# First attention's values in two halves by queries, and the late loads of the output stage after the last turn's sums

### What is the reference?

```python
q, k, v = (proj(w_q), proj(w_k), proj(w_v))          # per head: 1024 x 16
scores = jnp.einsum('bhqd,bhkd->bhqk', q, k) / jnp.sqrt(jnp.float32(D_K))
attn = jax.nn.softmax(scores, axis=-1)
out = jnp.einsum('bhqk,bhkd->bhqd', attn, v)
return jnp.einsum('bse,oe->bso', out.transpose(0, 2, 1, 3).reshape(B, S, HIDDEN), w_o)
# x = x + _layernorm(_L0_attn_ref(_layernorm(x)))
# x = x + _layernorm(_L0_ffn_ref(_layernorm(x)))      gated, 1376 wide
# then a causal attention with ALiBi and one key/value head, and an adapter as feed-forward part
```

### What was edited?

In the first attention the values of the step before are made in two parts by queries: columns 0 to 255 between the second and the third key product, columns 256 to 511 after all scores, as before. The first step of a turn keeps one part, and so does the whole causal attention. The output tile's piece that is sent within a step goes to the same middle place. At the end of each attention GpSimd waits for the last turn's sums to arrive before it sends the rest of x, now in two transfers with a semaphore each; the follower's first weights are sent at tile 6 instead of right then. VectorE inverts the last sums one tile later, and the adapter takes its weights at tiles 11, 13, 14 (before: 9, 11, 13).

```diff
--- before.py
+++ after.py
@@ -877,8 +877,8 @@
                     divide(last - 5 + (i - first_of[last] - 1) // 2)
             divide(last - 1)
             pool.wait_ge(pv_done, len(steps))
+            pool.wait_ge(s_moved, 16 * TURNS)
             out.load_rest(pool)
-            nxt.load_first(pool)
             for t in range(tiles_ahead, NT):
                 out.tile_root(pool, t)
                 if t == tiles_ahead + 4:
@@ -1008,7 +1008,7 @@
                     out.tile_shift(dve, t - 1)
                 if t + 2 < NT:
                     out.tile_low(dve, t + 2)
-                if t == tiles_ahead + 1:
+                if t == tiles_ahead + 2:
                     invert(last)
                 nxt.vector_tile(dve, t, out)
             out.tile_shift(dve, NT - 1)
@@ -1060,18 +1060,29 @@
                 pe.matmul(st_ps[0:UNITS, n % n_st, 0:P], maxes[:, t % 2, :], ident[:, :],
                           start=True, stop=True).then_inc(st_made, 1)
 
-            def values(i):
+            def values(i, a, b):
+
                 it, half, kt, first, _ = steps[i]
                 t = 2 * it + half
                 if i == first_of[t] and half == 0:
                     pe.wait_ge(v_set, it + 2)
                 if kt == 0 and t:
                     pe.wait_ge(o_out, t)
-                pe.wait_ge(st_used, max(exps_of[i]) + 1)
+                if a == first:
+                    pe.wait_ge(st_used, max(exps_of[i]) + 1)
                 for h in range(GH):
-                    ins = pe.matmul(o_ps[32 * h:32 * h + 32, first:HALF], vone[:, it % 2, kt, h % vh, :],
-                                    probs[:, (i % ring) * GH + h, first:HALF], start=kt == 0, stop=i + 1 == first_of[t + 1])
-                ins.then_inc(pv_done, 1)
+                    ins = pe.matmul(o_ps[32 * h:32 * h + 32, a:b], vone[:, it % 2, kt, h % vh, :],
+                                    probs[:, (i % ring) * GH + h, a:b], start=kt == 0, stop=b == HALF and i + 1 == first_of[t + 1])
+                if b == HALF:
+                    ins.then_inc(pv_done, 1)
+
+            def value_parts(i):
+
+
+                it, half, kt, first, _ = steps[i]
+                if first or i == first_of[2 * it + half] or causal:
+                    return [(first, HALF)]
+                return [(0, HALF // 2), (HALF // 2, HALF)]
 
             pe.wait_ge(const_loaded, 16 * len(constants))
             proj.tensor(pe)
@@ -1097,24 +1108,32 @@
                 if i == tiles_at:
                     pe.wait_ge(maxed, len(units))
                 tile, odd = divmod(i - tiles_at, 2)
-                keys, tile = 0, tile if 0 <= tile < tiles_ahead else None
-                for kind, *which in step_order(i):
+                tile = tile if 0 <= tile < tiles_ahead else None
+                order = step_order(i)
+                middle = next(n for n, item in enumerate(order) if item[0] == "key" and sum(
+                    o[0] == "key" for o in order[:n]) == 2)
+                if middle and order[middle - 1][0] == "row" and order[middle - 1][2] == 0:
+                    middle -= 1
+                parts = value_parts(i - 1) if i else []
+                for n, (kind, *which) in enumerate(order):
+                    if n == middle:
+                        if len(parts) == 2:
+                            values(i - 1, *parts.pop(0))
+                        if tile is not None:
+                            out.tile_piece(pe, tile, 2 * odd, s_ps)
                     if kind == "row":
                         row_scores(*which)
                     elif kind == "key":
                         key_scores(i, *which)
-                        keys += 1
-                        if keys == 2 and tile is not None:
-                            out.tile_piece(pe, tile, 2 * odd, s_ps)
                     else:
                         mask_keys(i, *which)
-                if i:
-                    values(i - 1)
+                for part in parts:
+                    values(i - 1, *part)
                 if tile is not None:
                     out.tile_piece(pe, tile, 2 * odd + 1, s_ps)
                 for t in turn_after.get(i, ()):
                     turn_max(t)
-            values(len(steps) - 1)
+            values(len(steps) - 1, steps[-1][3], HALF)
             for t in range(tiles_ahead, NT):
                 for c in range(DC):
                     out.tile_piece(pe, t, c, s_ps)
@@ -1149,14 +1168,16 @@
         self.rstd = sb(f"yrstd{tag}", [P, 4], F32)
         self.shift = sb(f"yshift{tag}", [P, 4], F32)
         self.yn = sb(f"yn{tag}", [P, 2, D], F32)
-        self.x_first, self.x_loaded, self.high_out, self.ready, self.made = (sems(n) for n in (
-            "x_first_loaded", "x_loaded", "ohT_ready", "oT_ready", "y_made"))
+        self.x_first, self.x_loaded, self.x_last, self.high_out, self.ready, self.made = (sems(n) for n in (
+            "x_first_loaded", "x_loaded", "x_last_loaded", "ohT_ready", "oT_ready", "y_made"))
         self.summed, self.meaned, self.padded, self.rooted, self.shifted, self.normed, self.added = (sems(n) for n in (
             "y_stats", "y_mean", "y_var_eps", "y_rstd", "y_shift", "y_normed", "x_added"))
 
     def x_in(self, t):
 
-        return (self.x_first, 16 * (t + 1)) if t < self.SLOTS else (self.x_loaded, 16)
+        if t < self.SLOTS:
+            return self.x_first, 16 * (t + 1)
+        return (self.x_loaded if t < NT - TB else self.x_last), 16
 
     def tile(self, t):
         return self.xt[:, t, :] if t < self.SLOTS else self.xu[:, t - self.SLOTS, :]
@@ -1172,8 +1193,9 @@
         engine.dma_start(self.tile(t), self.x[P * t:P * (t + 1), :]).then_inc(self.x_first, 16)
 
     def load_rest(self, engine):
-        engine.dma_start(self.xu[:, :, :], self.x[P * self.SLOTS:, :].rearrange("(t p) d -> p t d", p=P)
-                         ).then_inc(self.x_loaded, 16)
+        for nb, landed in ((NB // 2, self.x_loaded), (NB // 2 + 1, self.x_last)):
+            engine.dma_start(self.block(nb), self.x[BLK * nb:BLK * (nb + 1), :].rearrange("(t p) d -> p t d", p=P)
+                             ).then_inc(landed, 16)
 
     def tile_piece(self, pe, t, c, y_ps):
 
@@ -1293,20 +1315,22 @@
             self.shifts(dve)
         if t in (8, 10):
             norm_low(dve, self.n, 0, range(t - 8, t - 6))
-        if t in (9, 11, 13):
-            self.weights_low(dve, (t - 9) // 2)
+        if t in self.weights_at:
+            self.weights_low(dve, self.weights_at.index(t))
 
     def gpsimd_tile(self, pool, t, out):
         if t == 4:
             self.root(pool, out)
+        if t == 6:
+            self.load_first(pool)
 
     def scalar_tile(self, act, t, out):
         if t in (6, 7):
             self.norm_tiles(act, range(2 * t - 12, 2 * t - 10), out)
         if t in (8, 10):
             norm_high(act, self.n, 0, range(t - 8, t - 6))
-        if t in (9, 11, 13):
-            self.weights_high(act, (t - 9) // 2)
+        if t in self.weights_at:
+            self.weights_high(act, self.weights_at.index(t))
 
     def tensor_tile(self, pe, t):
         if t in (7, 9):
@@ -1315,6 +1339,7 @@
 
 class Gated(Follower):
 
+    weights_at = 9, 11, 13
 
     def __init__(self, probs_sb, fixed_sb, slack_sb, turn_sb, late_sb, weights_sb, rest_sb, sems, tag, banks, out, x, x_out,
                  ident, gate_w, gate_s, up_w, up_s, down_w, down_s):
@@ -1580,6 +1605,7 @@
 
 class Adapter(Follower):
 
+    weights_at = 11, 13, 14
 
     def __init__(self, probs_sb, fixed_sb, slack_sb, turn_sb, late_sb, weights_sb, rest_sb, sems, tag, banks, out, x, x_out,
                  ident, w_ap, b_ap, a_ap, bm_ap, p_ap):
```

### What does the profiler show before the change?

One profiled execution on the slowest core, in us unless ns is written; L12 is line 12 of the kernel. 1 busy time (PEld: TensorE's weight loads), 2 busy tenths in 40 slices (PEclk: granted clock), 3 DMA queues, 4 the chain that ended last, 5 costly groups with the idle time before them and its releaser, 6 DMA issues. The chain is left out here.

```text
span 2059.7 us, 31844 instructions
## 1 busy us (share of the span) xinstructions
PE 1906.8 (93%) x11664; PEld 1079.1 (52%) x11664; DVE 1405.4 (68%) x2438; ACT 1161.7 (56%) x2422; POOL 233.2 (11%) x284
## 2 busy tenths in 40 slices
PE   6999999999999999989999999399999999999784
PEld 4875333333333333368888888264444444444563
DVE  5346999999998999465334231567777777773677
ACT  3223878888887888744222221124777777776443
POOL 0000000110000000250011010100001110003513
PEclk9999999999999999999999999699999999999998
DMA  6592454435444451143010100463534543431201
GB/s 210 159 194 77 69 83 86 77 70 88 75 74 64 77 84 37 39 139 111 1 41 1 42 21 0 138 172 81 96 100 85 103 86 75 87 70 44 78 21 61
DMA packets 124572, 165.60 MB, mean 80 GB/s; under 512 B 49364, under 2 KB 59988, under 8 KB 124272
## 3 DMA queue, kind: packets, MB, share of 16 engines
q1 hardware_dynamic: 120080, 148.64, 33.0%
q0 software_dynamic: 4336, 14.93, 2.3%
HBM read 104.92 MB, written 58.06 MB: 79 GB/s over the span
## 5 line engine op out<-in xcount | busy, mean ns | idle before, releaser
L961 DVE TENSOR_REDUCE maxesB<-banksB 128x1 f32<-128x1024 f32 x512 | 601.6, 1215 | 86.7 <-PE banksB L1028 86.7
L911 ACT ACTIVATE probsB<-banksB 128x512 f32<-128x512 f32 x1024 | 529.6, 602 | 128.4 <-PE banksB L1039 128.2
L958 DVE CUSTOM_DVE_ANT_0 junkG<-banksG,rampG 128x896 bf16<-128x896 f32 (+7 forms) x512 | 367.7, 755 | 100.5 <-PE banksG L1028 94.7
L1039 PE MATMUL banksB<-q_stackB,k_stackB 50*128 50x512 f32 x1024 | 403.5, 471 | 4.4 <-ACT probsB L911 2.1
L911 ACT ACTIVATE probsG<-banksG 128x512 f32<-128x512 f32 (+3 forms) x768 | 326.0, 492 | 117.2 <-PE banksG L1050 65.7
L1028 PE MATMUL banksB<-k_stackB,q_stackB 48*128 48x512 f32 x1024 | 344.6, 442 | 4.0
L1039 PEld LDWEIGHTS banksB<-q_stackB,k_stackB 50*128 50x128 f32 x1024 | 166.8, 184 | 265.0 <-ACT probsB L911 231.3
L1039 PE MATMUL banksG<-q_stackG,k_stackG 54*128 54x512 f32 (+3 forms) x768 | 258.8, 413 | 22.0 <-ACT probsG L911 16.5
L1072 PE MATMUL banksB<-probsB,v_onesB 128*32 128x512 f32 x2048 | 274.2, 608 | 0.0
L1028 PE MATMUL banksG<-k_stackG,q_stackG 52*128 52x512 f32 (+3 forms) x768 | 247.9, 408 | 8.7 <-DVE maxesG L958 8.3
L1028 PEld LDWEIGHTS banksB<-k_stackB,q_stackB 48*128 48x128 f32 x1024 | 153.9, 185 | 86.0 <-DVE maxesB L961 75.1
(11 more groups left out here) (296 smaller groups left out, 2785.0 us busy)
## 6 DMA issues: line engine op xcount, KB each, us to landing
q_stackB<-q_parts SPq DMA_DIRECT2D x96, 128.0 KB
k_stackB<-k_parts SPq DMA_DIRECT2D x96, 128.0 KB
q_stackG<-q_parts SPq DMA_DIRECT2D x96, 128.0 KB
q_parts<-partsA SPq DMA_DIRECT2D x16, 512.0 KB, 4.0
k_parts<-partsA SPq DMA_DIRECT2D x16, 512.0 KB, 2.8
turns<-o_copyB SPq DMA_DIRECT2D x32, 256.0 KB, 2.2
q_parts<-partsF SPq DMA_DIRECT2D x16, 512.0 KB, 2.8
turns<-o_copyG SPq DMA_DIRECT2D x32, 256.0 KB, 3.1
```

The lines of the kernel that those rows point to most:

```text
L911: act.activation(probs[:, (i % ring) * GH + h, first:HALF], st_ps[:, n % n_st, first:HALF], ACT.Exp).then_inc(st_used, 1)
L958: dve.tensor_tensor_reduce(junk[:, n % JUNK, 0:width], scores, ramp[:, SEQ - width:SEQ], 1.0, LOWEST, ALU.add, ALU.max, out).then_inc(maxe ...
L961: dve.reduce_max(out, scores, AX.X).then_inc(maxed, 1)
L1039: ins = pe.matmul(st_ps[:, n % n_st, first:HALF], kst[at, it % 3, h % kh, kt * P:(kt + 1) * P], qst[at, it % 3, half, h % GS, first:HALF], ...
```

### How fast was the old version?

| | before |
|---|---|
| time, median of 3 (lowest, highest) | 2067.3 us (2067.06, 2076.23) |
| profiled execution: time, span | 2061.47 us, 2059.7 us |
| TensorE busy | 1906.8 us (93%) |
| TensorE weight loads | 1079.1 us (52%) |
| VectorE busy | 1405.4 us (68%) |
| ScalarE busy | 1161.7 us (56%) |
| GpSimd busy | 233.2 us (11%) |
| stretch 400 to 800 us (first attention): TensorE, VectorE, ScalarE busy | 396.17, 366.48, 321.11 us |
| granted TensorE clock in that stretch | 1.00 |

### What did the forecast say?

A loop of waits set the first attention's pace, 2.60 us a step; after the change VectorE would bound it at 2.46 us. 2067.3 - 28 (first attention), with 0 for the output stage, gives 2039 us, 8 chances in 10 between 2020 and 2064.

### Faster or slower?

Faster: a run takes 1.2% less time than it did.

The changed kernel takes 2047.36 us (median of 8 runs, 2032.99 to 2056.76), the kernel before in the same comparison 2067.93 us (8 runs, 2065.69 to 2079.77): a ratio of 0.9882, 95% interval 0.9854 to 0.9911. That is 1.2% or some 20 us faster; 28 us were forecast, and the time lies in the range.

What follows compares the result with a forecast made beforehand.

Steps and rivals of the forecast that it cites:

- 28 us were forecast: First attention, 256 steps: moving half the values saves 0.11 us per step, 28 us; at most 0.17 us, 43 us.
- the range: Whole kernel: 8 chances in 10 that the time lies between 2020 and 2064 us.
- The loop of waits: First attention: exponential 0.52, wait and key product 0.55, values and next key product 1.53, 2.60 us; change removes about 0.45.
- VectorE then bounds: First attention after the change: VectorE's reductions, copies and reciprocals set the pace, 2.46 us per step against 2.63 now.
- A second start costs 0.1 us: First attention, TensorE: starting the values a second time in a split step adds an estimated 0.1 us.
- TensorE's need: First attention, split step: 1.17 us of values and some 1.25 of scores, 2.4 us, close to VectorE's bound.
- the forecast: Whole kernel: 2039 us, from 2067.3 less 28 us; faster 0.77, within half a per cent 0.13, slower 0.10.
- the later loads and the later inversion: Output stage: GpSimd's new wait before its root of tile 4 against VectorE's 4.4 us wait; 0, within 4 us.

### Why was the prediction right, and where its steps failed?

**The main cause.** The change makes the kernel 1.2% faster (2047.4 against 2067.9 us, ratio 0.9882) mainly because, in seven of a turn's eight steps, half of the products with the values now stands in a wait that TensorE had anyway. The loop of waits (exponential, key product, a 1.00 us block of values, key product) was broken, ScalarE's idle time per step fell from 0.54 to 0.15 us, and an undisturbed turn of eight steps from 21.02 to 20.05 us. With the values whole again and all else as changed, the turn was 21.02 us and the time 2058.8 us, only 0.3% under before (2064.9 us beside it), so the split carries most of the gain. With the same two halves both behind the scores the turn was 21.06 us; with the whole block moved ahead of the third key product it was 21.90 us and the kernel 0.8% slower than before. It takes the half, and the place.

**The loop, as forecast.** The prediction read from one step's timeline that the loop and no engine set the pace, and that half a block would leave it. The kernels with both halves last and with the whole block moved bear that out: the products to be made were the same, and the turn followed the place and the size of the block.

**The size of that term, right for another reason.** 0.11 us per step or 28 us was forecast. Over the 29 turns in which all of it works, 0.97 us each are 28 us. Two of the steps behind the number were wrong, and that it came out all the same is in part luck:

- "VectorE then bounds" was wrong, and is the step that failed. With VectorE's reductions cut to half their width the turn stayed at 20.05 us (one run) while VectorE stood idle for 211 of 500 us. The limit is TensorE's sequence, as its timeline shows it: two pairs of score products (0.66 us) and half the values (0.57 us), twice, 2.46 us. The prediction had put TensorE's need at 1.17 us of values and 1.25 us of scores, 2.42 us; they are 1.14 and 1.32 us. VectorE's 2.46 us lay as near only by coincidence.
- "A second start costs 0.1 us" named the wrong thing. Two halves back to back took 1.07 us, as one block does. The cost comes with going from one kind of product to another: separated by scores, each half holds TensorE for 0.57 us, 1.14 for both against 1.00. The Trainium skill, in "TensorE: Matmul & The Clock Gate", "Step-by-step: what each phase is for", says that in a stream of products the draining of one overlaps the filling of the next; the two halves back to back agree (1.07 us). The halves with scores between them cost 0.14 us more; whether that is draining left exposed, no run shows.

**What was left out: the gain was partly given back.** In the profiled run the first attention became only 5.6 us shorter (last copy of a turn's output at 867.8 against 873.4 us). The 28 us went thus:

- 10.8 us were lost before the first copy (224.5 against 213.6 us): TensorE ran at half clock for 30.7 us at the start, against 6.8 us before. In a second trace of the same kernel that stretch was 3.4 us and the first copy came at 213.1 us, so this loss differs between executions of one kernel, and no run shows the change to be its cause.
- 11.5 us were lost in turns that took more than 20.05 us (13.3 us in 29 turns, against 1.9 us before, counted from 21.02). TensorE reaches the start of a turn earlier, but the turn's row maxima come by DMA no sooner: from their transposition on TensorE (the products with `ident`) to the product that waits for them it was 7.2 us in the changed kernel and 6.6 us before, in the turns shown here. TensorE stood 8.5 us in all for them from 200 to 850 us (the longest 2.60 and 1.87 us), before 1.4 us.

Timeline of TensorE in the kernel before:

```profile
647.10 0.38 PE L1060 MATMUL banksB<-ident,maxesB 128*16 128x128 f32 x2
...
653.71 0.50 PE L1039 MATMUL banksB<-q_stackB,k_stackB 50*128 50x512 f32 x1 [1.01 <-DMA q_stackB<-mpartsB]
```

And in the changed kernel:

```profile
477.58 0.38 PE L1060 MATMUL banksB<-ident,maxesB 128*16 128x128 f32 x2
...
482.26 0.64 PE L1074 MATMUL banksB<-probsB,v_onesB 128*32 128x256 f32 x8
484.77 0.49 PE L1039 MATMUL banksB<-q_stackB,k_stackB 50*128 50x512 f32 x1 [1.87 <-DMA q_stackB<-mpartsB]
...
485.50 1.08 PE L1074 MATMUL banksB<-probsB,v_onesB 128*32 128x256 f32 x8
...
487.67 1.08 PE L1074 MATMUL banksB<-probsB,v_onesB 128*32 128x256 f32 x8
```

And the same kernel's busy time, granted clock (third column from the end), DMA share and GB/s by stretches:

```profile
190.00:222.00 32.00, 32.00 (x173) 10.45 (x174) 18.41 (x16) 17.23 (x35) 1.06 (x2) 0.53 0.20 35
...
482.00:485.00 3.00, 1.13 (x14) 0.39 (x12) 1.59 (x2) 1.09 (x2) 0.00 (x0) 1.00 0.62 188
485.00:489.00 4.00, 4.00 (x26) 1.26 (x26) 2.45 (x3) 2.17 (x4) 0.09 (x1) 0.57 0.21 62
489.00:495.00 6.00, 6.00 (x54) 2.10 (x50) 5.90 (x7) 4.96 (x10) 1.04 (x2) 1.00 0.14 44
```

After 1.87 us without work the half block takes 1.08 us instead of 0.64 (485.50, 487.67): the clock has fallen to 1.2 GHz for 3.4 us. In three traces with split steps (the changed kernel twice, and the one with whole first turns) all eight falls between 230 and 850 us came 0 to 2 us after such a wait had ended, and those waits were 1.5 to 2.6 us long; their waits of 1.3 us and less had no fall behind them. The kernel before and the three with whole values or both halves last had one or two waits for the maxima there, of 1.0 us at most, and no fall; the one with half-width reductions, split but with waits of at most 1.1 us, had no fall either and its first to last copy took 636.8 us against 643.4. So a shorter step has a price: the wait itself and, behind it, the clock. That the wait causes the fall is what the order in the traces says; no run took the wait away alone. The Trainium skill, in the same page under "HAM oscillation — how this bites in real kernels", describes this sequence, a wait for a DMA between blocks of products and the next block at half rate. The traces here agree in the sequence; the waits drawn there are about 3 to 5 us long, and here 1.5 to 2.6 us went before a fall.

The mean clocks of the runs point the same way without showing it. The changed kernel's was 0.9717 in both sets of runs, that of before 0.977 (19 runs) and 0.976 (11 runs); at 1.9 us for each 0.001, this is 8 to 10 us. But the kernel that keeps its values whole in the first two turns only had 0.9765 (6 runs), no lower than before, with four falls behind waits in its trace. And a run's clock is also set elsewhere: ahead of the second attention and at its start TensorE stood at half clock in two stretches, 41 us together in four of the eight traces and 61 us in the other four, with whole values as well as with split ones. The changed kernel's times follow its clock, from 2033.0 us at 0.978 to 2056.8 us at 0.966; what moves the clock from run to run was not separated. At 0.978 the changed kernel takes 2034.8 us by the line through its runs, 4 us under the forecast.

**The second stretch at the output stage.** The prediction counted the later loads and the later inversion as 0 within 4 us. GpSimd's wait for the sums was real (6.5 us) and delayed one shift by 2.8 us, but VectorE's wait of 4.4 us was gone, and the stage came out 3.1 us shorter. GpSimd's additions to x never waited for the later loads. The second half of the kernel (from 909.13 us before and from 900.47 us after to the end) was 3.6 us shorter; in the second attention a good part of it lies (first to last copy 475.4 us before, 472.6 after), and this was not followed further. Over the runs these parts of the change, alone, made the kernel 6 us faster (2058.8 against 2064.9 us; 0.1 to 0.5%), more than the forecast's 0 and somewhat more than its 4.

**The sum** on the terms' true sizes, for the profiled run: -28 for the shorter steps, +12 for waits and clock within turns, +11 for the clock at the start, -3 and -4 for what follows, is -12 us, which is what the spans show (2059.7 and 2047.4 us). The median of the runs gained 20. That the whole gain came near the forecast is in part luck: some 6 us counted as nothing came in, and more than that went out again in waits and clock that the prediction did not have.

### What carries over to other kernels?

Where no engine is full, write down the loop of waits from one step's timeline and look for work in it that could stand in one of its own waits; then move only as much as fits in that wait, since here the whole block moved lost 23 us (2082.2 against 2058.8 us), and half of it moved won some 18 (0.9882 of the time before, against 0.9969 with the values whole). Count a switch between kinds of products on TensorE (0.14 us here), not the number of products. And when a stage gets faster, ask what arrives by DMA on its own schedule at the stage's boundaries: a short new wait there came, in these traces, just before TensorE's clock fell.

### What did the runs show of the hardware?

- Sixteen products of 256 columns, in four column groups, took the same 1.07 us as eight of 512 and held TensorE the same 1.00 us; each half alone, between other products, took 0.64 us and held it 0.57 us.
- TensorE's clock fell from 2.4 to 1.2 GHz after waits of 1.5 to 2.6 us in an otherwise dense stretch, and stayed there for 3.4 to 17 us, with TensorE working all the while.
- At the same place in the program, the start of the first attention, the half-clock stretch was 30.7 us in one execution of a kernel and 3.4 us in another. One profile of a kernel is not enough to judge its clock.
- VectorE's recorded time of a reduction (1214 and 1219 ns) hardly told how full it was: the reductions stood 1.23 us apart in the changed kernel without idle time in the records, and with half as many columns to reduce (691 ns each) the kernel kept the same pace.
